# Last key tile of two heads in shared products, the last routing regrouped, and a tail in half batches

## The chip, the cores and the metric

One Trainium2 chip, of which the kernel uses one core. The metric is the time of one execution on the device in microseconds, the median of the runs shown.

## The reference

A post-norm layer on x of 4 batches x 512 tokens x 128 features, in float32. First causal attention with 16 heads whose keys and queries have 128 features and whose values have 8, a residual and a norm; then a mixture of 8 experts (hidden size 512), of which each token uses the best two, a residual and a norm.

```python
y = einsum('bnd,hde->bhne', x, Wkqv) + bkqv[None, :, None, :]
k, q, v = y[..., :128], y[..., 128:256], y[..., 256:]
A = softmax(where(tril, q @ k.T / sqrt(128), -inf))
x = layernorm(x + (A @ v).reshape(4, 512, 128) @ Wp + bp)
logits = ln(x, router_ln_scale, router_ln_bias) @ router_w.T + router_b
topw, topi = top_k(softmax(logits), 2);  topw = topw / sum(topw)
expert_e(x) = gelu(ln(x, ls_e, lb_e) @ W1_e.T + B1_e) @ W2_e.T + B2_e
x = layernorm(x + sum over the two chosen e of gate_e * expert_e(x))
```

## The kernel before

All five engines run hand-ordered programs and meet at semaphores. A "head" g here is one of the 64 pairs of batch and head, four batches of 16. The key and query weights are multiplied together ahead of the loop, so per head there is one matrix `m_all`; `fold(g)` forms t = M x for all 512 tokens. Products are in a 32-bit format of reduced precision, so x, t and the weights are split into a high and a low part, and `three` makes three products (high-high, high-low, low-high) for one.

**The attention loop.** Step k of TensorE does `row_scores(k + 1)` (only high parts, for the maxima of the rows), every fourth step `values` of four heads, `fold(k + 2)`, a piece of spare work for the batch before (projection, transposes, router, positions: table `MID`), and `scores(k)`. `scores` computes the scores transposed, keys by queries, for the four key tiles m = 0 to 3 of 128 keys; the causal mask leaves 512, 384, 256 and 128 query columns of them. To each it adds a shift by one more product: all-ones times `diag`, a diagonal matrix of minus the row's maximum. Key tiles 1 and 3 lie side by side in one bank of 512 columns and share one shift product of 512 (`T_AT`). Each head's `diag` has five blocks: four by query tile, and the last once more behind them, so that the one behind key tile 1 is that of key tile 3.

VectorE takes the row maxima (L768), forms t_lo (L759), and does the routing of the batch before. GpSimd turns the maxima of head k + 1 into shifts (L490, L492) and diagonals (L495, L496) in `spread_shift`, zeroes the triangles in head k - 1's probabilities by L478 (two instructions, of two tiles of 128 columns each), multiplies biases (`bias_product`, L466, steps 4 to 18) and sends routed rows by indirect DMA (`SENDS`, steps 27 to 34 and 43 to 50 one by one, 59 to 62 two at a time). ScalarE takes exp in two instructions, 512 columns (L627) and the other 768 (L628), into one of five buffers `p32`, and saves t_hi (L621) in one of TB = 3 buffers. TensorE waits for the first exp of head g - 1 before key tile 0 and for the second before key tile 1, since the scores use the same banks. The 8 loads of w1 rows, w1 columns and the clearing of the `slots` tensor go through SyncE's queue; the next load waits for VectorE's use of the last.

**The tile stage.** The routed rows lie in DRAM by expert in tiles of 128; `NK` = 39 tiles are worked off. For tile k: TensorE's first layer of k + 1, second layer of k - 2, transpose of tile k + 3 (L1295), transposes of k's hidden layer (L1369); VectorE adds the bias (L1055), forms the low part of the transposed tile (L1003), gates y of k - 2 (L1065). Between these stands the last batch's own tail, from its last values to its routing, by place: `TILE_PE`, `TILE_ACT` and `TILE_DVE` say ahead of or behind which piece of which tile. "J" is the router, "R1", "R2" compare and rank logits, "R3" keeps two, "R4" margins, "Q" counts positions on TensorE, "H" is tanh on ScalarE, "R5" slots, "R6" gates; "count", "experts" and "slots" form the last level of the table that says which rows a tile from 16 on has. GpSimd sends the last batch's rows after y of tile 2. SyncE fetches tile 16 when the table is there and these sends have landed.

**The end.** When all y rows are in DRAM, SyncE loads batches 0 and 2 and ScalarE's queue batches 1 and 3 (512 KB each, two rows per token). Per batch VectorE adds the two rows and takes the moments, GpSimd computes 1 / std (L526, L528), ScalarE normalises the four tiles (L739), SyncE stores.

Of the kernel before, what the change touches and what calls it, by code (L numbers as in the profile page):

```python
# [18 lines left out]
TB = 3  # L19
# [7 lines left out]
V_ALL_AT = 2 * TB * N + 2 * (JT + 1) * P + 4 * JT + 4 * JT + 3 * N // 2 + N + 8 * JT + H + NT * H + 2 * VC  # L27
# [71 lines left out]
def post_ln_layer(nc, x, xT_in, wkT_in, wqT_in, wv_in, wp_in, columns, rows, elb, w1, w1T_in, w2T_in, b2_in, out):  # L99
# [10 lines left out]
    with ctx:  # L110
# [97 lines left out]
        diag = [sb(f"diag{p}", [P, JT + 1, P], f32r, early) for p in range(2)]  # L208
# [38 lines left out]
        sT = ps_sT[:].rearrange("p a n -> p (a n)")[:, 0:SC]  # L247
# [63 lines left out]
        s_out = [sem(f"out{b}_stored") for b in range(B)]  # L311

# [14 lines left out]
        def dve_done(n):  # L327
# [10 lines left out]
        TILE_PE = {(0, "T"): ["P"], (1, "L1"): ["N"], (1, "T"): ["A"], (2, "L1"): ["C"], (3, "T"): ["G"], (4, "L1"): ["J"], (5, "T"): ["Q"]}  # L338
        TILE_ACT = {(1, "gelu"): ["A"], (3, "gelu"): ["G"], (4, "first"): ["Y"], (5, "gelu"): ["H"]}
        TILE_DVE = {(0, "y"): ["E"], (1, "first"): ["N"], (2, "first"): ["C", "S"], (2, "y"): ["Z"], (4, "h"): ["R1", "R2"], (5, "first"): ["R3", "R4"],  # L340
                    (5, "h"): ["R5"], (6, "h"): ["R6"], (8, "h"): ["count"], (9, "h"): ["experts"], (10, "h"): ["slots"]}
# [8 lines left out]
        def load_y(b):  # L350

            src = y_dram[2 * b * N:2 * (b + 1) * N, :].rearrange("(j p i) d -> p j (i d)", p=P, i=2)
            return y_in[:, b * JT:(b + 1) * JT, :, :].rearrange("p j i d -> p j (i d)"), src
# [3 lines left out]
        def _(sp):  # L357
# [57 lines left out]
            for b in (0, 2):  # L415
                sp.dma_start(*load_y(b)).then_inc(s_yin[b], 16)
            for b in range(B):
                sp.wait_ge(s_fin[b], 1)
                sp.dma_start(out[b].rearrange("(j p) d -> p j d", p=P), x_out[:, b, :, :]).then_inc(s_out[b], 16)
            for b in range(B):  # L420
                sp.wait_ge(s_out[b], 16)


        @block.gpsimd
        def _(pool):
# [45 lines left out]
            def mask_probabilities(g):  # L471
# [3 lines left out]
                for at in (0, 7 * P):  # L475
                    stride = 4 * P if at == 0 else P
                    view = p32[:, g % NP, at:at + 2 * stride].rearrange("p (a n) -> p a n", a=2)[:, :, 0:P]
                    ins = pool.affine_select(out=view, in_=view, compare_op=ALU.is_ge, fill=0.0, base=0,  # L478
                                             pattern=[[0, 2], [1, P]], channel_multiplier=-1)
# [976 lines left out]
```

## Time and profile before

| | |
|---|---|
| median of 3 runs | 450.6 us (450.04 to 451.18) |
| the profiled execution | 450.34 us |
| its span, from first to last instruction | 448.6 us |
| TensorE busy (share of the span), instructions | 402.6 us (90%), 2814 |
| TensorE weight loads | 336.4 us (75%), 2814 |
| VectorE | 310.2 us (69%), 1091 |
| GpSimd | 275.7 us (61%), 543 |
| ScalarE | 214.3 us (48%), 386 |
| mean granted TensorE clock | 0.975 of 2.4 GHz |

The span starts with the program's first instruction; what lies around it makes the rest of an execution's time. Engines are named PE (TensorE products), PEld (its weight loads), DVE (VectorE), ACT (ScalarE), POOL (GpSimd) and SP (SyncE); SPq is SyncE's DMA queue. A line number such as L1169 is a line of the kernel. What stands in brackets behind an instruction is how long its engine had been idle and for whose instruction it waited.

### The profile page before, as it was taken

How to read it: one execution, taken by the hardware profiler on the slowest of the kernel's cores; microseconds unless marked ns; L12 is line 12 of the kernel's file. 1: busy time of each engine (PE TensorE's matmuls, PEld its weight loads, DVE VectorE, ACT ScalarE, POOL GpSimd, SP SyncE). 2: the span in 40 equal slices, each digit the busy share in tenths (PEclk: the TensorE clock that was granted, in tenths of full speed). 3: DMA queues.
4: the chain of work that ended last, by engine and by line, in shares of the span. 5: the costliest groups of instructions: out<-in, count | busy, mean ns of one | idle time of the engine just before them, and what ended most of it. 6: DMA issues, size and time to landing. Idle time of an engine off the chain costs nothing.

```text
span 448.6 us, 9410 instructions
## 1 busy us (share of the span) xinstructions
PE 402.6 (90%) x2814; PEld 336.4 (75%) x2814; DVE 310.2 (69%) x1091; ACT 214.3 (48%) x386; POOL 275.7 (61%) x543
## 2 busy tenths in 40 slices
PE   4999998989999899999989999998899889999700
PEld 3787877777787778878777787876767779999600
DVE  7885879576857856565798556779548887776443
ACT  2464446455464544537434453654355445555304
POOL 4199476675675579767467966847825477444513
PEclk9999999999999999999999999999999999999955
DMA  8900455453920000000000013010220023210153
GB/s 268 324 20 1 151 172 182 163 195 131 298 74 0 2 19 13 20 0 2 2 6 14 21 64 92 0 49 14 71 53 26 27 78 103 77 51 31 41 187 94
DMA packets 30591, 35.22 MB, mean 79 GB/s; under 512 B 3008, under 2 KB 20704, under 8 KB 30544
## 3 DMA queue, kind: packets, MB, share of 16 engines
q1 hardware_dynamic: 26640, 27.83, 20.1%
q0 software_dynamic: 2272, 4.71, 3.1%
q10 hardware_dynamic: 1632, 2.10, 1.5%
q8 instruction: 24, 0.39, 0.4%
q14 instruction: 23, 0.19, 0.1%
HBM read 18.66 MB, written 15.96 MB: 77 GB/s over the span
## 4 chain that ended last, share of the span: by engine, by line
PE 69%; DVE 11%; POOL 7%; issue 6%; DMA 3%; ACT 2%; DVEq 1%; POOLq 0%; SPq 0%; ACTq 0%
PE ps_o L1182 8%; PE ps_sT L1169 7%; PE ps_sT L1129 7%; PE ps_sT L1130 7%; PE ps_sT L1128 6%; PE ps_rows L1144 6%; PE ps_sT L1359 6%; PE ps_t L1128 3%; PE ps_t L1129 2%; PE ps_t L1130 2%; PE ps_rows L1128 2%; DVE row_scratch L768 2%; PE ps_rows L1130 2%; PE ps_rows L1129 2%; POOL diag L495 2%
## 5 line engine op out<-in xcount | busy, mean ns | idle before, releaser
L768 DVE CUSTOM_DVE_ANT_0 row_scratch<-ps_rows,causal_row 128x256 bf16<-128x256 f32 (+3 forms) x256 | 110.3, 486 | 53.8 <-PE ps_rows L1144 52.9
L627 ACT ACTIVATE p<-ps_sT,p_bias 128x512 f32<-128x512 f32 x64 | 44.0, 687 | 111.9 <-PE ps_sT L1169 111.9
L478 POOL TENSOR_SCALAR_AFFINE_SELECT p<-p 128x256 f32<-128x256 f32 x128 | 51.3, 425 | 53.9 <-ACT p L628 53.1
L1129 PE MATMUL ps_sT<-t_lo,xt_hi 128*128 128x512 f32 (+3 forms) x256 | 82.0, 320 | 0.0
L1130 PE MATMUL ps_sT<-t_hi,xt_lo 128*128 128x512 f32 (+3 forms) x256 | 82.0, 320 | 0.0
L1128 PE MATMUL ps_sT<-t_hi,xt_hi 128*128 128x512 f32 (+3 forms) x256 | 81.3, 318 | 0.2 <-ACT p L627 0.2
L1169 PE MATMUL ps_sT<-diag,onesr 128*128 128x512 f32 (+1 forms) x192 | 72.3, 376 | 3.7 <-POOL diag L496 3.6
L495 POOL TENSOR_TENSOR diag<-ident,shift 128x512 fp32r<-128x512 f32 x64 | 67.1, 1048 | 5.0
L759 DVE SCALAR_TENSOR_TENSOR t_lo<-ps_t,t_bias,t_hi 128x512 fp32r<-128x512 f32 x64 | 47.8, 747 | 29.9 <-ACT t_hi L621 29.9
L621 ACT ACTIVATE t_hi<-ps_t,t_bias 128x512 fp32r<-128x512 f32 x64 | 44.0, 688 | 37.2 <-PE ps_t L1130 37.1
L628 ACT ACTIVATE p<-ps_sT,p_bias 128x768 f32<-128x768 f32 x64 | 57.2, 894 | 0.0
L545 POOL DMA_INDIRECT expert_rows<-y_s,z_in x39 | 37.3, 958 | 30.1 <-DVE y_s L1065 25.6
L1129 PEld LDWEIGHTS ps_sT<-t_lo,xt_hi 128*128 128x128 f32 x256 | 48.2, 188 | 7.0
L1128 PEld LDWEIGHTS ps_sT<-t_hi,xt_hi 128*128 128x128 f32 x256 | 48.4, 189 | 4.8 <-issue 0.8
L1130 PEld LDWEIGHTS ps_sT<-t_hi,xt_lo 128*128 128x128 f32 x256 | 48.3, 189 | 2.9
L1144 PE MATMUL ps_rows<-xt_hi,t_hi 128*128 128x512 f32 (+3 forms) x256 | 48.0, 309 | 1.1 <-DVE row_max L768 1.1
L1144 PEld LDWEIGHTS ps_rows<-xt_hi,t_hi 128*128 128x128 f32 x256 | 42.6, 188 | 4.3 <-ACT t_hi L621 1.5
L1359 PEld LDWEIGHTS ps_sT<-w_s,hT 128*128 128x128 f32 x312 | 40.4, 191 | 3.1
L1169 PEld LDWEIGHTS ps_sT<-diag,onesr 128*128 128x128 f32 x192 | 36.3, 189 | 8.6 <-POOL diag L496 6.1
L1359 PE MATMUL ps_sT<-w_s,hT 128*128 x312 | 41.1, 275 | 0.0
L1055 DVE TENSOR_TENSOR h_pre<-ps_rows,b_b 128x512 f32<-128x512 f32 x39 | 26.9, 691 | 17.9 <-PE ps_rows L1130 15.9
L1182 PE MATMUL ps_o<-p,v_all 128*32 128x128 f32 (+3 forms) x512 | 37.8, 436 | 0.0
(247 smaller groups left out, 723.5 us busy)
## 6 DMA issues: line engine op xcount, KB each, us to landing
slots<-z_lo SPq DMA_DIRECT2D x8, 1048.0 KB
z_in<-slots SPq DMA_DIRECT2D x39, 65.5 KB, 1.9
w_raw<-in_w1T SPq DMA_DIRECT2D x8, 256.0 KB, 2.8
w_rows<-in_w SPq DMA_DIRECT2D x8, 256.0 KB, 3.1
w_s<-in_w2T SPq DMA_DIRECT2D x8, 256.0 KB, 5.7
b_b<-hidden_biases SPq DMA_DIRECT2D x4, 512.0 KB, 3.7
slots<-z_hi SPq DMA_DIRECT2D x8, 196.5 KB
wkT<-in_wkT SPq DMA_DIRECT2D x4, 258.0 KB, 6.5
```

Of the source, the lines that this page charges most:

```text
L478: ins = pool.affine_select(out=view, in_=view, compare_op=ALU.is_ge, fill=0.0, base=0, pattern=[[0, 2], [1, P]], channel_multiplier=-1)
L495: pool.tensor_tensor(diag[q][:, 0:JT, :], ident_b, shift[:, q, :].unsqueeze(2).to_broadcast([P, JT, P]), ALU.mult)
L628: act.activation(p32[:, g % NP, N:SC], sT[:, N:SC], ACT.Exp, bias=p_bias[:], scale=float(D) ** -0.5).then_inc(s_exp, 1)
L759: dve.scalar_tensor_tensor(t_s[1][:, g % TB, :], ps_t[:], t_bias[:, head_of(g):head_of(g) + 1], t_s[0][:, g % TB, :].bitcast(f32), op0=ALU ...
L768: ins = dve.tensor_tensor_reduce(row_scratch[:, bk, at:at + n], ps_rows[:, bk, at:at + n], causal_row[:, N - n:N], 1.0, 2 * MASKED, ALU.ad ...
L1128: pe.matmul(dst, lhs[0], rhs[0], start=start, stop=False)
L1129: pe.matmul(dst, lhs[0], rhs[1], start=False, stop=False)
L1130: return pe.matmul(dst, lhs[1], rhs[0], start=False, stop=stop)
L1144: ins = pe.matmul(ps_rows[:, bk, at:at + (j + 1) * P], t_s[0][:, g % TB, j * P:(j + 1) * P], xt[0][:, b * N:b * N + (j + 1) * P], start=(a ...
L1169: ins = pe.matmul(sT[:, T_AT[m]:T_AT[m] + n], onesr[:], tiles[:, m * P:m * P + n], start=False, stop=True)
L1182: ins = pe.matmul(ps_o[a * VS:(a + 1) * VS, m * P:N], v_all[:, head_of(g), b * JT + m, :], p32[:, g % NP, T_AT[m]:T_AT[m] + w], start=(m = ...
L1359: ins = pe.matmul(y_bank[k % 2][:, 0:D], hT[:, k % 3, c * P:(c + 1) * P], w2_s[:, bass.ds(e, 1), c, :].rearrange("p a d -> p (a d)"), star ...
```

## The change

**Attention.** Key tile 3 is no longer computed in each head. An odd head computes it for itself and for the even head before it in products of 256 columns: the operand is two blocks of 128 columns out of neighbouring buffers of t (so TB = 4), and the shift product takes two blocks of a new `last_diag` of four. Key tile 1's shift product has 384 columns, and the scores now fill three banks whole, key tile 2 at the end of the third and the pair ahead of it. Exp is three instructions: even heads 512, 384 and 256 columns; odd heads 512, two blocks of 384 at once, and 128 for the even head's buffer. Masks: even heads two instructions (two tiles, one tile), odd heads three (two, two, one).

**Last routing.** The places of "Q", "H", "R3" to "R6" and of the table's three pieces are moved.

**End.** Each batch is loaded as two halves, one on each queue, in order of batches. ScalarE normalises tiles 0 and 1 of the last batch, VectorE tiles 2 and 3, and the last store is made in two.

```diff
-TB = 3
+TB = 4
-        diag = [sb(f"diag{p}", [P, JT + 1, P], f32r, early) for p in range(2)]
+        diag = [sb(f"diag{p}", [P, JT, P], f32r, early) for p in range(2)]
+        last_diag = sb("last_diag", [P, 4, P], f32r, early)
...
-        TILE_PE = {..., (4, "L1"): ["J"], (5, "T"): ["Q"]}
-        TILE_ACT = {..., (4, "first"): ["Y"], (5, "gelu"): ["H"]}
-        TILE_DVE = {..., (4, "h"): ["R1", "R2"], (5, "first"): ["R3", "R4"],
-                    (5, "h"): ["R5"], (6, "h"): ["R6"], (8, "h"): ["count"], (9, "h"): ["experts"], (10, "h"): ["slots"]}
+        TILE_PE = {..., (4, "L1"): ["J"], (4, "T"): ["Q"]}
+        TILE_ACT = {..., (4, "first"): ["Y"], (5, "first"): ["H"]}
+        TILE_DVE = {..., (4, "h"): ["R1", "R2", "R3", "R4"],
+                    (5, "first"): ["R5", "R6"], (7, "h"): ["count"], (9, "h"): ["experts"], (11, "h"): ["slots"]}
...
# SyncE, end
-            for b in (0, 2):
-                sp.dma_start(*load_y(b)).then_inc(s_yin[b], 16)
             for b in range(B):
+                sp.dma_start(*load_y(b, 0)).then_inc(s_yin[b], 16)
+            for b in range(B - 1):
                 sp.wait_ge(s_fin[b], 1)
                 sp.dma_start(out[b].rearrange("(j p) d -> p j d", p=P), x_out[:, b, :, :]).then_inc(s_out[b], 16)
+            sp.wait_ge(s_fin_half, 1)
+            sp.dma_start(last[:, 2:JT, :], x_out[:, LATE, 2:JT, :]).then_inc(s_out_half, 16)
+            sp.wait_ge(s_fin[LATE], 1)
+            sp.dma_start(last[:, 0:2, :], x_out[:, LATE, 0:2, :]).then_inc(s_out[LATE], 16)
...
# GpSimd
+                if g % 2 == 0:
+                    views = [mine[:, 0:8 * P].rearrange("p (a n) -> p a n", a=2)[:, :, 0:P], mine[:, 8 * P:9 * P].unsqueeze(1)]
+                else:
+                    views = [mine[:, 0:8 * P].rearrange("p (a n) -> p a n", a=2)[:, :, 0:P], mine[:, 7 * P:9 * P].rearrange("p (a n) -> p a n", a=2),
+                             before_it[:, 7 * P:8 * P].unsqueeze(1)]
...
# ScalarE
+                part(mine[:, 0:N], sT[:, 0:N]).then_inc(s_exp0, 1)
+                if g % 2 == 0:
+                    part(mine[:, N:N + 3 * P], sT[:, N:N + 3 * P])
+                    part(mine[:, 8 * P:SC], sT[:, m2_at:3 * N]).then_inc(s_exp, 1)
+                else:
+                    upper = sT[:, 2 * P:12 * P].rearrange("p (a n) -> p a n", a=2)[:, :, 2 * P:5 * P]
+                    part(mine[:, N:SC].rearrange("p (a n) -> p a n", a=2), upper)
+                    part(before_it[:, 7 * P:8 * P], sT[:, pair_at:pair_at + P]).then_inc(s_exp, 1)
...
-            for b in (1, 3):
-                act.dma_start(*load_y(b)).then_inc(s_yin[b], 16)
+            for b in range(B):
+                act.dma_start(*load_y(b, 1)).then_inc(s_yin[b], 16)
...
-                for j in range(JT):
+                for j in range(2 if b == LATE else JT):
...
# VectorE, end
+            dve.wait_ge(s_frstd, B)
+            for j in range(2, JT):
+                ins = dve.tensor_scalar(x_out[:, LATE, j, :], x_fin[:, LATE, j, :], mv[:, LATE, j, 0:1], rstd_f[:, LATE, j:j + 1], ALU.subtract, ALU.mult)
+            ins.then_inc(s_fin_half, 1)
...
# TensorE, scores
+                keys = [[w[:, b * N + m * P:b * N + (m + 1) * P] for w in xt] for m in range(JT)]
+                for m in range(JT - 1):
+                    n = (JT - m) * P
+                    at = m2_at if m == 2 else m * N
+                    if m == 1:
                         wait(pe, s_exp, g)
+                    three(sT[:, at:at + n], keys[m], [w[:, g % TB, m * P:N] for w in t_s], stop=False)
+                    if m == 0:
                         pe.wait_ge(s_diag, g + 1)
+                    if m == 2 and g % 2 == 1:
+                        pair = sT[:, pair_at:pair_at + 2 * P]
+                        three(pair.rearrange("p (a n) -> p a n", a=2), keys[3], [w[:, (g - 1) % TB:(g - 1) % TB + 2, 3 * P:N] for w in t_s],
+                              start=False, stop=False)
+                        pe.matmul(pair, onesr[:], last_diag[:, (g - 1) % 4:(g - 1) % 4 + 2, :].rearrange("p a n -> p (a n)"), start=False, stop=False)
+                    ins = pe.matmul(sT[:, at:at + n], onesr[:], tiles[:, m * P:N], start=False, stop=True)
```

## Rows read from the trace of the kernel before

**Rows 1.** Busy time by stretch: stretch, us, busy per engine (instructions), clock, DMA.
```profile
60.00:325.00 265.00, 257.12 (x1775) 209.87 (x1774) 184.34 (x682) 130.59 (x201) 181.57 (x385) 1.00 0.21 67
343.00:367.00 24.00, 20.51 (x150) 18.22 (x150) 20.97 (x79) 10.19 (x28) 13.10 (x15) 1.00 0.13 41
```

**Rows 2.** Timeline of one step (head 38): start us, us, engine, line, instruction.
```profile
202.71 0.69 ACT L627 ACTIVATE p<-ps_sT,p_bias 128x512 f32<-128x512 f32 x1 [1.79 <-PE ps_sT L1169]
...
203.30 0.89 ACT L628 ACTIVATE p<-ps_sT,p_bias 128x768 f32<-128x768 f32 x1
...
204.36 0.77 POOL L478 TENSOR_SCALAR_AFFINE_SELECT p<-p 128x256 f32<-128x256 f32 x2 [1.67 <-ACT p L628]
...
204.77 0.34 PE L1128 MATMUL ps_sT<-t_hi,xt_hi 128*128 128x384 f32 x1
...
205.29 0.22 PE L1128 MATMUL ps_sT<-t_hi,xt_hi 128*128 128x128 f32 x1
...
205.57 0.45 PE L1169 MATMUL ps_sT<-diag,onesr 128*128 128x512 f32 x1
...
205.86 0.28 PE L1128 MATMUL ps_sT<-t_hi,xt_hi 128*128 128x256 f32 x1
...
206.33 0.74 PE L1144 MATMUL ps_rows<-xt_hi,t_hi 128*128 128x512 f32 x4
...
206.67 0.40 POOL L496 TENSOR_TENSOR diag<-ident,shift 128x128 fp32r<-128x128 f32 x1
...
208.78 0.39 PE L1169 MATMUL ps_sT<-diag,onesr 128*128 128x512 f32 x1
```

**Rows 3.** Timeline of GpSimd in the setup.
```profile
4.07 0.29 POOL L452 TENSOR_SCALAR_AFFINE_SELECT ident<-ident 128x128 f32<-128x128 f32 x1 [0.16 <-POOL ident L451]
4.33 0.29 POOL L455 TENSOR_SCALAR_AFFINE_SELECT causal_row<-causal_row 128x128 bf16<-128x128 bf16 x1
```

**Rows 4.** Timeline, diagonals and their use: head 4, and head 16's wait.
```profile
37.11 0.40 POOL L496 TENSOR_TENSOR diag<-ident,shift 128x128 fp32r<-128x128 f32 x1
...
37.78 0.40 PE L1169 MATMUL ps_sT<-diag,onesr 128*128 128x512 f32 x1
...
98.05 0.50 PE L1169 MATMUL ps_sT<-diag,onesr 128*128 128x512 f32 x1 [1.53 <-POOL diag L496]
```

**Rows 5.** Timeline of VectorE and TensorE around head 59 of the last batch.
```profile
296.09 0.75 DVE L759 SCALAR_TENSOR_TENSOR t_lo<-ps_t,t_bias,t_hi 128x512 fp32r<-128x512 f32 x1 [2.02 <-ACT t_hi L621]
...
304.45 0.65 PE L1189 MATMUL ps_rows<-ident,o_s 128*128 128x128 f32 x4 [1.18 <-DVE row_max L768]
```

**Rows 6.** Timeline of TensorE, head 63.
```profile
323.67 0.50 PE L1169 MATMUL ps_sT<-diag,onesr 128*128 128x512 f32 x1 [0.62 <-POOL diag L496]
```

**Rows 7.** Timeline of the tile stage, all engines.
```profile
339.27 1.11 DVE L877 TENSOR_SCALAR z_lo<-xs,mv,rstd_z 128x128 f32<-128x128 f32 x4
...
342.94 0.19 DVE L883 TENSOR_TENSOR logits<-ps_o,rbias 128x32 f32<-128x32 f32 x1 [0.24 <-PE ps_o L1214]
...
352.68 0.98 POOL L539 DMA_INDIRECT slots<-z_lo,slot_i  x1 [6.04 <-DVE z_lo L938]
...
360.55 0.30 PE L1295 MATMUL ps_t<-ident,z_in 128*128 128x128 f32 x1 [1.36 <-DVE zT_lo L1003]
...
363.11 0.17 DVE L972 TENSOR_SCALAR tile_ei<-tile_e 128x23 int32<-128x23 f32 x1
...
365.13 2.56 SPq L386 DMA_DIRECT2D z_in<-slots  x3
...
366.42 0.48 PE L1128 MATMUL ps_rows<-w_hi,zT_hi 128*128 x1
```

**Rows 8.** The tail: busy time of one microsecond (last number GB/s), and the timeline.
```profile
430.00:431.00 1.00, 0.00 (x0) 0.00 (x0) 0.00 (x0) 0.00 (x0) 0.00 (x0) 0.50 1.09 387
...
432.27 0.69 DVE L1118 TENSOR_TENSOR x_fin<-y_in 128x512 f32<-128x512 f32 x1 [8.72 <-DMA y_in<-expert_rows]
...
442.51 1.65 ACT L739 ACTIVATE x_out<-x_fin,offset_f,rstd_f 128x128 f32<-128x128 f32 x4 [0.17 <-POOL offset_f L528]
```

More of the change, by code:

```diff
@@ L347, in tiles_of, with load_y @@
             return bk.rearrange("p (j n) -> p j n", j=JT)
-        def load_y(b):
-            src = y_dram[2 * b * N:2 * (b + 1) * N, :].rearrange("(j p i) d -> p j (i d)", p=P, i=2)
-            return y_in[:, b * JT:(b + 1) * JT, :, :].rearrange("p j i d -> p j (i d)"), src
+        def load_y(b, half):
+            t = b * JT + half * JT // 2
+            src = y_dram[2 * t * P:2 * (t + JT // 2) * P, :].rearrange("(j p i) d -> p j (i d)", p=P, i=2)
+            return y_in[:, t:t + JT // 2, :, :].rearrange("p j i d -> p j (i d)"), src
         @block.sync
@@ L494, in spread_shift @@
                 wait(pool, s_sT, g - 1)
-                pool.tensor_tensor(diag[q][:, 0:JT, :], ident_b, shift[:, q, :].unsqueeze(2).to_broadcast([P, JT, P]), ALU.mult)
-                pool.tensor_tensor(diag[q][:, JT, :], ident[:], shift[:, q, JT - 1:JT].to_broadcast([P, P]), ALU.mult).then_inc(s_diag, 1)
+                pool.tensor_tensor(diag[q][:], ident_b, shift[:, q, :].unsqueeze(2).to_broadcast([P, JT, P]), ALU.mult)
+                pool.tensor_tensor(last_diag[:, g % 4, :], ident[:], shift[:, q, JT - 1:JT].to_broadcast([P, P]), ALU.mult).then_inc(s_diag, 1)
             def both_rstd(b):
@@ L626, in exp, with part @@
                     act.wait_ge(s_pv, (g - NP) // 4 + 1)
-                act.activation(p32[:, g % NP, 0:N], sT[:, 0:N], ACT.Exp, bias=p_bias[:], scale=float(D) ** -0.5).then_inc(s_exp0, 1)
-                act.activation(p32[:, g % NP, N:SC], sT[:, N:SC], ACT.Exp, bias=p_bias[:], scale=float(D) ** -0.5).then_inc(s_exp, 1)
+                def part(out, scores):
+                    return act.activation(out, scores, ACT.Exp, bias=p_bias[:], scale=float(D) ** -0.5)
+                mine, before_it = p32[:, g % NP, :], p32[:, (g - 1) % NP, :]
+                part(mine[:, 0:N], sT[:, 0:N]).then_inc(s_exp0, 1)
[6 more added lines that the diff above has]
+                    part(before_it[:, 7 * P:8 * P], sT[:, pair_at:pair_at + P]).then_inc(s_exp, 1)
             def save_half(n):
```

34 lines of the change are left out of this document (13 added, 21 removed).

## The prediction

> **What bounds the kernel now.** I read the page's busy shares first, then the busy time by stretch, then a single step of the attention loop instruction by instruction, then each wait of TensorE, then the tile stage and the tail. The attention loop (60 to 325 us of the span and some steps before it) keeps TensorE busy 257.1 us of 265.0 at the full granted clock, 2.4 GHz; VectorE has 184.3 us and GpSimd 181.6 us in the same time [rows 1]. So a shorter row of products there is time gained, except in the few places where TensorE waits for another engine. In the step shown the reader is to take distances between starts, not durations, since the ends of pipelined products are modelled. Three products of 384 columns take 204.77 to 205.29, 0.173 us each; three of 128 columns take 205.29 to 205.57 and the shift product of 512 behind them 0.29; four of 256 take 205.86 to 206.33, 0.1175 each [rows 2]. A product of 128 columns thus costs what one of 256 does: 2.4 GHz would stream 128 columns in 0.053 us. This waste is what the change goes for. In the tile stage (343 to 367 us) VectorE is busy 20.97 of 24.0 us and TensorE 20.51 [rows 1]: VectorE's long routing jobs hold back the split of the next tile, for which TensorE waits (1.36 us once) [rows 7]. In the tail TensorE has ended, and a chain of loads, VectorE, GpSimd, ScalarE and the store sets the time.
>
> **Key tiles 1 and 3, TensorE.** Before, two heads spend 2 x (0.28 + 0.29) = 1.14 us on their six products of 128 and two shift products of 512. After, each shift product of key tile 1 has 384 columns, 2 x 0.173 = 0.346, and the odd head adds three products of 256 and a shift product of 256, 4 x 0.1175 = 0.47. Sum 0.816, saved 0.324 per pair, 32 pairs: 10.4 us. All other columns and products are as before. Unknown is only the operand of the new products, two blocks of 128 columns that lie 512 apart; from below 0.113 (the pace above), from above 0.29, the shift product of 512 in the same rows; I take 0.1175, as other operands of the same size run at it.
>
> The rule that speaks against this: the Trainium skill, "TensorE: Matmul & The Clock Gate", Back-to-back issue gap, gives for a sustained stream of weight loads and products about 81 ns at 128 columns. By that, the three small products would cost 0.24 and not 0.34 us (0.28 and the 0.06 by which the product behind them is late), and the saving would be 64 x 0.1 = 6 us less. The trace disagrees with the 81 ns: here the products of 128 stand 0.11 apart, so the sum keeps to the rows.
>
> **ScalarE.** Exp of 512 takes 0.69, of 768 0.89 [rows 2], so 0.2 per 256 columns and 0.29 fixed, of which about 0.1 overlaps with the next. Even heads now do 512, 384, 256: the last ends 0.09 later. Odd heads do 512, 768, 128: 0.29 later. The next head's key tile 1 waits for this end; it lies at 204.19 and the first product of 384 starts at 204.77, 0.58 us of cover. 0.29 is left. Cost nothing; if the cover were gone, each 0.1 us would be 3.2 us. Queued behind it are the mask on GpSimd and the save of t_hi, which is not wanted before TensorE's next fold.
>
> **GpSimd.** A pair of masks of 256 takes 0.77 [rows 2], one of 128 starts 0.26 before the next [rows 3]. Even heads go to 0.64 (half of 0.77 and 0.26), odd heads to 1.03 (0.77 and 0.26), so 0.13 more for two heads, and the odd one also starts 0.29 later. Its diagonals are ready at 207.07 and used at 208.78 [rows 2]: 1.7 us of cover in a plain step, so nothing there.
>
> **Where TensorE waits for others, the saving is lost.**
> (a) Start: GpSimd works without a break from the first diagonals; those of head 4 are ready at 37.51, used at 37.78 [rows 4]. Heads 0 to 3 would save 0.65, 0.27 can be had: 0.4 lost.
> (b) Weight preparation: at heads 8, 12, 16 and 20, where this comes in turn with the values, TensorE waits for GpSimd, which waits for a load that VectorE released (the longest, 1.53 us, at head 16) [rows 4]. The window holds scores of one pair: 0.32 lost each time, but the mask in it is an even one, 0.13 shorter: 0.2 x 4 = 0.8.
> (c) Batches 0 and 1, head 27 and 43: TensorE waits 1.18 us for VectorE's maxima behind routing work (the row shows the third such place); VectorE has been busy without a break since it waited for t_hi at 296.09 [rows 5]. That window holds one pair: 2 x 0.32 = 0.7 lost.
> (d) Last batch: the same chain goes on into GpSimd with two sends a step until head 63, where TensorE waits again [rows 6]. Three pairs of savings, 1.0, are lost, and GpSimd's masks in it (odd, even, odd) add 0.4.
> (e) After the last scores, values of the last four heads wait for head 63's masks: exp 0.29 later, mask 0.26 longer, nothing over it: 0.5.
> Attention: 10.4 - 0.4 - 0.8 - 0.7 - 1.4 - 0.5 = 6.6 us. Bounds: 3.5 (GpSimd behind in more places), 9.
>
> **Last routing.** Work is moved, not removed. VectorE does ranking, choice and margins of the last batch in one place after tile 4 and slots and gates ahead of tile 6's bias; its table pieces go from tiles 8, 9, 10 to 7, 9, 11, with a free tile between. TensorE's positions move up one tile and now wait for the choice: ranking starts at 342.94 [rows 7] and has about 2.5 us to go, TensorE would be there 1.2 us sooner; behind that wait stand the next first layer and the transposes, for which VectorE has no time anyway. Between 343 and 367 TensorE is idle 3.5 us [rows 1], all of it in such waits; spaced out, each piece fits into the slack of two tiles. Gain 3.5 - 1.2 = 2.3. Next limit: tile 16 needs the table, written at 363.3, and the last batch's sends, which start at 352.68 and end by 365.13, when SyncE fetches; TensorE's tile 14 starts at 366.42 [rows 7]. Gates come 3 us sooner, so the sends land near 362; the table stays at about 363.4, so the fetch can start 1.7 us sooner than at 365.13, while TensorE would be there 2.3 sooner. I take off 0.3, as the fetch of before had some room: 2.0 us, bounds 0 and 3.
>
> **End.** The four loads of 512 KB run side by side; batch 0's is awaited until 432.27, the engines moving 387 GB/s [rows 8]. Issued as halves on both queues in order of batches, batch 0 no longer shares with batch 1: 524 KB at 387 GB/s is 1.35 us sooner. VectorE then goes from batch to batch without a wait, as before. Last norm: ScalarE's four tiles take 1.65 at 0.39 a tile [rows 8]; two less save 0.78. VectorE's two (0.28 each, by four such in 1.11 [rows 7]) end before that. The second store carries half the bytes: 0.2 (0 to 0.4). The other store's issue fits between. Sum 2.3, bounds 0.8 and 2.8.
>
> The Trainium skill ("Trainium Kernel Development and Optimization", Key Constraints) says that queues share the same engines and that issuing from several only saves issue time. By it the halves gain nothing on the load; the sum would be 9.5 instead of 10.9.
>
> **Sum.** 6.6 + 2.0 + 2.3 = 10.9 us. The profiled execution took 450.34 us around its span of 448.6, the median of the runs shown is 450.6, so 439.7.
>
> **Rivals.**
> *GpSimd becomes the bound* in more of the loop: three masks in odd heads, and sends of batches 0 and 1. For: the small covers of (a), and (d). Against: 1.7 us in plain steps. It would take some 3 us more: 442.7. Chance 0.13.
> *Halves bring nothing*: both queues are served in turn, so all batches land late alike. For: loads side by side share now. Against: each queue's own order still puts batch 0 first. 1.35 us less: 441.1. Chance 0.1.
> *The routing move gives nothing*: TensorE's new wait for positions and tile 16's late fetch eat it: 441.7. Chance 0.15.
> *Pair products are slow*: the two-block operand streams at half pace. For: the trace has no operand of two blocks, so nothing shows its pace. Against: it has the columns, the weights and the memory of the others. At 0.173 each, 3 x 0.056 x 32 = 5.3 us go: 445. From 0.23 each on, 10.9 us are gone and the kernel is slower: 0.25 gives 3 x 0.1325 x 32 = 12.7, so 452.4. Chance of the first 0.04, of the second 0.04. That they eat the gain to within 0.3% of before: 0.02.
>
> **How the numbers follow.** Forecast 0.52 (439.7, within about 2 us). All cases but the slow pair products are faster by 4 us or more. Less than 0.3% either way, 1.35 us, is what a measurement of this kernel cannot tell from no change: 0.02. Faster 0.94, slower 0.04. The range goes up to 444.5, which takes in two of the rivals together (GpSimd and routing, 444.7, nearly), and down to 436.5: attention 8, tiles 3, end 2.8 is 13.8, 436.8.
>
> **What would show it.** Right: TensorE 2814 - 64 = 2750 products; starts of the pair products 0.117 apart; scores of even heads 0.40 us shorter and of odd ones 0.07 longer (0.47 less 0.397); ScalarE's 128-column exps of 0.4; waits for GpSimd at heads 8 to 20 longer by 0.2 each, at 63 by over 1; a wait of TensorE for VectorE's choice in tile 4 of about 1.2 and nearly none at tiles 8 to 13; 3.6 us from issue of the loads to VectorE's first sum, and two tiles of 0.87 us on ScalarE at the end. Wrong: pair products over 0.15 apart; TensorE waiting for exp ahead of key tile 1 in even heads; waits for diagonals in plain steps; batch 0 landing 5 us after its issue.

## The result and the profile after

The kernel after takes 445.85 us (median, 444.05 to 447.05) against 450.32 beside it: ratio 0.989, 95% interval 0.986 to 0.992. It is 4.5 us faster; 10.9 were forecast, and the range ended at 444.5. Its profiled execution took 447.05 us around a span of 445.2, against 448.6 before: 3.4 us in this pair.

What the change says it does is there. The page of the kernel after, engines (busy us, share, instructions):
```profile
PE 397.8 (89%) x2750; PEld 332.4 (75%) x2750; DVE 313.8 (70%) x1093; ACT 223.4 (50%) x448; POOL 280.2 (63%) x575
```
Timeline of TensorE in the kernel after, the scores of head 39 with the pair's products (start us, us, engine, line, instruction):
```profile
205.68 0.48 PE L1156 MATMUL ps_sT<-t_hi,xt_hi 128*128 128x512 f32 x1
...
207.03 0.34 PE L1158 MATMUL ps_sT<-t_hi,xt_lo 128*128 128x384 f32 x1
207.20 0.33 PE L1199 MATMUL ps_sT<-diag,onesr 128*128 128x384 f32 x1
207.38 0.28 PE L1156 MATMUL ps_sT<-t_hi,xt_hi 128*128 128x256 f32 x1
...
208.07 0.28 PE L1198 MATMUL ps_sT<-last_diag,onesr 128*128 128x256 f32 x1
208.19 0.28 PE L1199 MATMUL ps_sT<-diag,onesr 128*128 128x256 f32 x1
208.31 0.57 PE L1172 MATMUL ps_rows<-xt_hi,t_hi 128*128 128x512 f32 x2
```
The eight products of 256 columns go at (208.31 - 207.38) / 8 = 0.116 us, and the product behind the 384-column shift follows it by 0.18. From head 21 on, the steps (from the start of one head's scores to the next's) of an even head with nothing beside it are 0.36 us shorter on average than before, those of an odd head 0.08 longer: 0.27 a pair, not 0.324.

Where the gain went is read from one event at a time: its start before minus its start after. "Again" is a second profiled execution of the same kernel (run e1_again, span 442.1).

| stretch | forecast | after | again |
|---|---|---|---|
| setup, to head 0's scores | 0 | -1.13 | +0.19 |
| head 0's scores to head 63's | 8.5 | 5.78 | 5.90 |
| head 63 and the values of the last four | -1.9 | -2.94 | -1.41 |
| tiles, to tile 14 | 2.3 | 1.34 | 1.36 |
| step of tile 14 to 16 | -0.3 | -0.39 | -0.31 |
| loads, to VectorE's first sum | 1.35 | 0.74 | 0.73 |
| last norm and store, to the end | 0.98 | 0.0 | 0.0 |
| sum | 10.9 | 3.4 | 6.5 |

Two rows of it differ between two executions of one kernel, by 1.3 and 1.5 us. The setup's code is the same in all kernels; its first products (0.26 us each, eight in 2.09) reach full pace (0.15) near 10 us in the second execution and near 13 in the first. The other row is a wait. Timeline of TensorE at head 63, kernel after:
```profile
317.24 0.30 PE L1325 MATMUL ps_t<-ident,z_in 128*128 128x128 f32 x1 [0.65 <-DVE zT_lo L1027]
...
319.94 0.79 PE L1199 MATMUL ps_sT<-diag,onesr 128*128 128x512 f32 x1 [1.54 <-POOL last_diag L510]
320.54 0.52 PE L1156 MATMUL ps_sT<-t_hi,xt_hi 128*128 128x384 f32 x1
```
and busy time by stretch there (the number ahead of the DMA share is the granted clock):
```profile
317.00:320.00 3.00, 1.22 (x5) 0.68 (x5) 0.39 (x2) 1.32 (x4) 2.73 (x7) 0.98 0.07 22
320.00:323.00 3.00, 3.00 (x11) 2.90 (x12) 0.00 (x0) 0.00 (x0) 2.64 (x4) 0.50 0.13 42
```
Where [rows 6] waited 0.62 us, TensorE waits 1.54, for GpSimd, which was busy 2.73 of the 3 us. TensorE was busy only 1.22 of these 3 us, and behind that its clock is 0.50, 1.2 GHz, until 323; products of 384 stand 0.32 apart instead of 0.18. The same stretch in the second execution:
```profile
318.47 0.50 PE L1199 MATMUL ps_sT<-diag,onesr 128*128 128x512 f32 x1 [1.51 <-POOL last_diag L510]
318.81 0.34 PE L1156 MATMUL ps_sT<-t_hi,xt_hi 128*128 128x384 f32 x1
```
```profile
319.00:321.00 2.00, 2.00 (x15) 1.86 (x15) 0.00 (x0) 0.34 (x1) 1.68 (x3) 1.00 0.10 34
```
The wait is the same, the clock stays at 1.00 (2.4 GHz), and the rest of head 63 takes 1.5 us less.

The routing and the end, timeline of the kernel after (these answer to [rows 7, 8]):
```profile
343.69 0.18 PE L1253 MATMUL ps_o<-kept_before,ones_b 128*128 128x40 bf16 x1 [0.97 <-issue]
...
348.86 0.30 PE L1325 MATMUL ps_t<-ident,z_in 128*128 128x128 f32 x1 [0.95 <-DVE zT_lo L1027]
...
362.35 0.17 DVE L996 TENSOR_SCALAR tile_ei<-tile_e 128x23 int32<-128x23 f32 x1
...
365.38 0.33 PE L1325 MATMUL ps_t<-ident,z_in 128*128 128x128 f32 x1 [0.17 <-DMA z_in<-slots]
...
424.64 1.93 SPq L420 DMA_DIRECT2D y_in<-expert_rows  x4
424.66 2.01 ACTq L759 DMA_DIRECT2D y_in<-expert_rows  x4
428.87 0.69 DVE L1142 TENSOR_TENSOR x_fin<-y_in 128x512 f32<-128x512 f32 x1 [7.98 <-DMA y_in<-expert_rows]
...
438.89 0.20 POOL L542 TENSOR_TENSOR offset_f<-neg_mean,rstd_f 128x4 f32<-128x4 f32 x1
439.12 0.88 ACT L763 ACTIVATE x_out<-x_fin,offset_f,rstd_f 128x128 f32<-128x128 f32 x2 [0.17 <-POOL offset_f L542]
...
440.03 0.40 SPq L428 DMA_DIRECT2D out<-x_out  x1
```
ScalarE's last work is 0.88 us as forecast, and the last store is issued 4.2 us earlier than before (444.2 to 440.0). The span ends only 3.4 earlier: 5.2 us behind the store's issue instead of 4.4. But from the start of GpSimd's last operation it is 448.6 - 442.28 = 6.3 before and 445.2 - 438.89 = 6.3 after. What fills that time stands in the view of line 110, where the program ends. In the kernel before (duration in ns, at us):
```profile
L110 POOLq DRAIN  x1: 6133/6133/6133, 442.2 to 442.2; - x1
L110 SPq DRAIN  x1: 13/13/13, 446.7 to 446.7; - x1
```
and after:
```profile
L110 POOLq DRAIN  x1: 6135/6135/6135, 438.9 to 438.9; - x1
L110 SPq DRAIN  x1: 13/13/13, 442.5 to 442.5; - x1
```
This drain stands behind an engine's own program; past it, all engines wait for one another (a semaphore each at 445.2). SyncE, which waits for the stores to land, is through at 446.7 and 442.5, 1.9 and 2.7 us ahead of the span's end. GpSimd's drain takes 6.13 us, to 448.4 and 445.0, and the span ends 0.2 behind it.

### The profile page after: what moved, and what is told of

It is laid out like the page before. It is cut to its first block, busy times and chain, and to the rows that moved or that the text cites. A ratio compares the mean times of both kernels' runs of the same rounds, so it can differ in the third digit from the quotient of the medians.

```text
span 445.2 us, 9382 instructions
## 1 busy us (share of the span) xinstructions
PE 397.8 (89%) x2750; PEld 332.4 (75%) x2750; DVE 313.8 (70%) x1093; ACT 223.4 (50%) x448; POOL 280.2 (63%) x575
## 4 chain that ended last, share of the span: by engine, by line
PE 63%; DVE 13%; POOL 8%; issue 7%; ACT 4%; DMA 3%; DVEq 1%; SPq 0%; POOLq 0%; ACTq 0%
PE ps_o L1212 8%; PE ps_sT L1156 6%; PE ps_sT L1158 6%; PE ps_sT L1199 6%; PE ps_sT L1157 6%; PE ps_rows L1172 5%; PE ps_sT L1389 5%; PE ps_t L1156 3%; ACT p L642 3%; POOL p L492 3%; DVE row_scratch L792 2%; PE ps_t L1157 2%; PE ps_t L1158 2%; POOL diag L509 2%; PE ps_rows L1156 2%
## 5 line engine op out<-in xcount | busy, mean ns | idle before, releaser
L642 ACT ACTIVATE p<-ps_sT,p_bias 128x512 f32<-128x512 f32 (+2 forms) x192 | 104.4, 615 | 100.7 <-PE ps_sT L1199 100.4
L492 POOL TENSOR_SCALAR_AFFINE_SELECT p<-p 128x256 f32<-128x256 f32 (+1 forms) x160 | 55.5, 376 | 45.9 <-ACT p L642 45.2
L1156 PE MATMUL ps_sT<-t_hi,xt_hi 128*128 128x256 f32 (+2 forms) x224 | 76.6, 342 | 0.2 <-ACT p L642 0.2
L1158 PE MATMUL ps_sT<-t_hi,xt_lo 128*128 128x256 f32 (+2 forms) x224 | 74.1, 331 | 0.0
L1157 PE MATMUL ps_sT<-t_lo,xt_hi 128*128 128x256 f32 (+2 forms) x224 | 73.8, 329 | 0.0
L1199 PE MATMUL ps_sT<-diag,onesr 128*128 128x512 f32 (+2 forms) x192 | 66.2, 345 | 5.0 <-POOL last_diag L510 4.9
L1156 PEld LDWEIGHTS ps_sT<-t_hi,xt_hi 128*128 128x128 f32 x224 | 42.5, 190 | 4.8 <-issue 0.6
L1157 PEld LDWEIGHTS ps_sT<-t_lo,xt_hi 128*128 128x128 f32 x224 | 42.6, 190 | 4.3
L1158 PEld LDWEIGHTS ps_sT<-t_hi,xt_lo 128*128 128x128 f32 x224 | 42.5, 190 | 2.9
L700 ACT ACTIVATE zT_hi<-ps_t 128x128 fp32r<-128x128 f32 x39 | 10.8, 278 | 41.6 <-PE ps_t L1325 41.6
```

The source lines that it names most:

```text
L642: return act.activation(out, scores, ACT.Exp, bias=p_bias[:], scale=float(D) ** -0.5)
L1156: pe.matmul(dst, lhs[0], rhs[0], start=start, stop=False)
L1157: pe.matmul(dst, lhs[0], rhs[1], start=False, stop=False)
L1158: return pe.matmul(dst, lhs[1], rhs[0], start=False, stop=stop)
L1199: ins = pe.matmul(sT[:, at:at + n], onesr[:], tiles[:, m * P:N], start=False, stop=True)
```

## The experiments

Ratios are to the kernel before on the same chip, with 95% intervals; medians in us. "Changed" is the kernel after, 0.989 and 445.85 us. The experiments ran on several chips, with medians of the kernel before from 449.7 to 450.95; where a kernel is called so much faster than the changed one, that is the difference of the medians, and by the ratios it is up to 0.8 us less.

**The same kernel again.**

> The changed kernel once more, to see what of its trace comes back. Theory: two things in its profiled execution belong to the kernel, the stretch at half the clock in the scores of head 63 (320 to 323.2 us, after TensorE's waits of 0.65 and 1.54 us) and the full price of weight preparation; its late clock rise in the setup (about 13 us against about 11 in the kernel before, 1.13 us of span) does not, and the median gain stays at 4 to 5 us. Rival: the half clock at head 63 is a chance of that one execution; then it is gone here with about 1.5 us of the span.

446.0 (443.8 to 446.7), 0.989 [0.987, 0.992]. Of the six times two are near 443.9 and four at 446.0 or more. The first theory was half wrong: the waits of 0.62 and 1.51 us are the kernel's, the half clock is not in every execution. Weight preparation, the other half, cost 0.2 us in the first execution and nothing in this one. The gain of the stretch to head 63 repeats within 0.12 us.

**The three parts alone**, each as the lines of the change's diff that belong to it, on the kernel before.

> Only the attention part (256-column products of the last key tile, four time-wise buffers, three exponents and the split triangles); routing and end as in the kernel before. My prediction had 6.6 us faster for it. Theory after the two traces: 10.4 us gross was too much, since a pair saves 0.27 to 0.29 us and not 0.324, the even steps next to a division on VectorE save nothing, and head 63 loses 1.5 us to the clock; so 2 to 3.5 us faster than before. Rival: the part does give 6 us or more alone, and it is the other two parts that lose against it.

447.8, 0.993 [0.990, 0.995]: 3.0 us. Its trace has the wait (1.54 us) and the half clock.

> Only the last batch's routing moved (positions ahead of the sixth tile's products, slots and gates in one block, table pieces at tiles 7, 9, 11). The prediction had 2.0 us faster; the two traces show 1.3 us from the first layer of tile 6 to that of tile 14 and 0.4 us given back at tile 15. Theory: 0.8 to 1.5 us faster. Rival, as forecast: 2.0 us. Second rival: nothing, since the gathers that follow wait for the same transfers.

450.1, 0.998 [0.997, 1.000]: 0.7 us. In the trace tile 14's first layer comes 1.33 us closer to tile 4's than before, and 0.42 of it is gone at tile 16.

> Only the end (half batches of the returned rows on both queues, last batch's final norm shared with VectorE, its store in two). The prediction had 2.3 us (1.35 load, 0.78 norm, 0.2 store); the two traces show 0.74 of load, 0.8 of norm and 0.8 us lost behind the last store's issue. Theory: 0.7 to 1.6 us faster. Rival: the loss behind the last store is a chance of one execution, and the end gives 1.5 to 2.3 us.

450.1, 0.999 [0.998, 1.001]: 0.7 us by the medians, which the interval does not tell from nothing; by its trace 0.65 from the loads to the end. 3.0 + 0.7 + 0.7 = 4.4, the whole: as far as these intervals tell, the parts don't disturb each other, and each is smaller than forecast.

**The sends of the third batch.** Two edits on the changed kernel:
```diff
-SENDS |= {16 * (B - 2) + 27 + _n: (B - 2, [2 * _n, 2 * _n + 1]) for _n in range(JT)}
+SENDS |= {16 * (B - 2) + 27 + _n: (B - 2, [_n]) for _n in range(JT)}
...
             mask_probabilities(G - 1)
+            for n in range(JT, 2 * JT):
+                send_rows(B - 2, n)
             late_rstd()
```


> The changed kernel with one thing moved: in heads 59 to 62 GpSimd issues one send of the third batch's rows a step instead of two, and the other four go behind the triangles of head 63. Theory: the matrix of head 63 comes 1.9 us (two sends of 0.95) earlier, so TensorE's wait of 1.5 us there goes, and with it the half clock that followed in two of three profiled executions; the values of the last four heads no longer wait behind it. Some 2 us faster than the changed kernel in its median (444.0), and spread less. Rival: the first gathered rows of tiles 8 and later now land later and the wait moves into the tile stage; then no gain at tile 14 and after, though head 63 ends earlier.

443.0 (442.4 to 443.5), 0.983 [0.981, 0.985]: 2.9 us faster than the changed kernel, and the times lie within 1.0 us. Timeline of TensorE at head 63 in it:
```profile
317.02 0.50 PE L1200 MATMUL ps_sT<-diag,onesr 128*128 128x512 f32 x1 [0.16 <-POOL last_diag L510]
```
The stretch "head 63 and the values" loses 0.07 us instead of 1.41 or 2.94, and nothing comes back at tile 8 or later. So the two sends a step were the cause of the wait. The clock stays at 1.00 there in this trace and in the four others with the sends late; with the wait it fell in five of eight.

**The division first.**
```diff
+                for name, b in MID_AT.get(k, []):
+                    if name in ("O0", "O1"):
+                        divide_by_sums(b, int(name[1]), spare_bank)
                 if k + 2 < G:
                     save_t_lo(k + 2)
...
-                    if name in ("O0", "O1"):
-                        divide_by_sums(b, int(name[1]), spare_bank)
-                    elif name == "C":
+                    if name == "C":
```


> The changed kernel with VectorE's division of the attention sums put ahead of the lower half of the folded head in the steps that have both. Theory: in steps 10, 18, 26, 34, 42, 50 and 58 TensorE's row scores wait for that division, which frees the spare bank, so the shorter scores of an even head gain nothing there; with the division first, 0.2 to 0.35 us come back in each of the seven, 1.5 to 2.4 us at head 63. Rival: the lower half comes later by the two divisions and TensorE waits for that instead, so nothing changes.

444.4, 0.987 [0.984, 0.989]. Timeline of the changed kernel at head 34, TensorE and VectorE:
```profile
183.76 0.75 DVE L783 SCALAR_TENSOR_TENSOR t_lo<-ps_t,t_bias,t_hi 128x512 fp32r<-128x512 f32 x1
...
184.81 0.49 DVE L812 TENSOR_TENSOR sa<-ps_rows,o_inv 128x128 f32<-128x128 f32 x2
...
184.97 0.28 PE L1199 MATMUL ps_sT<-diag,onesr 128*128 128x256 f32 x1
...
185.36 0.84 PE L1172 MATMUL ps_rows<-xt_hi,t_hi 128*128 128x512 f32 x4
```
and of this kernel:
```profile
182.53 0.49 DVE L812 TENSOR_TENSOR sa<-ps_rows,o_inv 128x128 f32<-128x128 f32 x2
...
182.93 0.74 DVE L783 SCALAR_TENSOR_TENSOR t_lo<-ps_t,t_bias,t_hi 128x512 fp32r<-128x512 f32 x1
...
183.44 0.28 PE L1200 MATMUL ps_sT<-diag,onesr 128*128 128x256 f32 x1
183.56 0.75 PE L1173 MATMUL ps_rows<-xt_hi,t_hi 128*128 128x512 f32 x4
```
In the changed kernel the row scores start 0.39 behind the last shift product, where 0.12 is plain, once the division (end 185.3) has freed the bank. The step from head 34's scores to head 35's took 4.24 us before, 4.25 changed, 3.86 here; steps 18 and 50 likewise (3.92, 3.86). Steps 10, 26, 42 and 58 did not move (5.57 at 26 as in the changed kernel, 5.56): that half of the theory falls. There TensorE waits for VectorE's maxima, 1.47 us, as in [rows 5] with 1.18. The three steps together are worth 1.1 us.

Both kernels show why the bank was shut. From the start of step 34's scores, the division ended at 2.27 us and the row scores began at 2.56 in the kernel before: the bank had been free for 0.29. In the changed one ScalarE, with an odd head's longer exp ahead of it, starts t_hi 0.25 later, VectorE's t_lo and the division behind it come 0.12 later (end 2.40), while TensorE, with the scores shortened, would come at 2.16, as it does with the division first.

**The last store whole.**
```diff
             sp.wait_ge(s_fin_half, 1)
-            sp.dma_start(last[:, 2:JT, :], x_out[:, LATE, 2:JT, :]).then_inc(s_out_half, 16)
             sp.wait_ge(s_fin[LATE], 1)
-            sp.dma_start(last[:, 0:2, :], x_out[:, LATE, 0:2, :]).then_inc(s_out[LATE], 16)
+            sp.dma_start(out[LATE].rearrange("(j p) d -> p j d", p=P), x_out[:, LATE, :, :]).then_inc(s_out[LATE], 16)
```

> The changed kernel with the last batch stored whole, once both engines have its norm, instead of in two halves 0.55 us apart. In four traces the time from the issue of the last store to the end of the span is 4.4 us with whole stores and 5.15 to 5.2 us with the split one. Theory: the split store itself costs 0.7 us behind its issue, so this one is 0.6 us faster than the changed kernel. Rival: what costs is that the last store comes so soon behind the third batch's (1.0 us instead of 2.2), which still holds the queue; then nothing changes.

444.5 (443.4 to 447.0), 0.987 [0.984, 0.989]; its span ends 5.2 us behind the store's issue (438.94 to 444.1), as with the split one, and 6.35 behind the start of GpSimd's last operation. Its median is 1.3 us below the changed kernel's, with times that spread over 3.6, so the medians settle nothing; the trace says that splitting was not the cause. The rival, that the third store came too close, was not right either: further down one issued 0.5 us behind it needs only 3.3.

**Half batches alone**, on the kernel before, with the change's `load_y`.
```diff
-            for b in (0, 2):
-                sp.dma_start(*load_y(b)).then_inc(s_yin[b], 16)
+            for b in range(B):
+                sp.dma_start(*load_y(b, 0)).then_inc(s_yin[b], 16)
```
and the same on ScalarE's queue with `load_y(b, 1)`.

> The kernel before with only the returned rows loaded in half batches on both queues. The prediction had 1.35 us. The traces of the whole change show 0.74 us for the first sum on VectorE. Theory: 0.6 to 0.8 us faster than before, all of it ahead of the first sum. Rival: 1.35 us as forecast, with the difference lost to something else in the whole change.

449.75, 0.998 [0.997, 0.999]: 0.8 us. From the loads' issue to the first sum it is 4.21 us, against 4.97 before: 0.76.

**GpSimd busy for longer.**
```diff
             for b in range(B):
                 last_rstd(b)
+            pool.tensor_tensor(std_z[:], var_eps[:, LATE, :], neg_half[:], ALU.pow)
```


> The changed kernel with one more power on GpSimd (into a scratch tile, 1.0 us) behind its last offset; no store waits for it. In ten traces the span ends 6.28 to 6.36 us after the start of GpSimd's last operation, whatever the stores do (4.4 us after the last one's issue in the kernels with the old norm, 5.15 in those with the shared one). Theory: GpSimd's end sets the end of the execution, so this kernel is 1.0 us slower than the changed one, and its span ends some 6.3 us after the added power. Rival: the last store sets it, and nothing changes.

447.3 (444.9 to 448.1), 0.992 [0.989, 0.994]: 1.5 us slower than the changed kernel by the medians, with the forecast 1.0 inside the spread. The trace is sharper. Its timeline:
```profile
436.52 1.02 POOL L605 TENSOR_TENSOR std_z<-var_eps,neg_half 128x4 f32<-128x4 f32 x1
...
437.51 0.41 SPq L428 DMA_DIRECT2D out<-x_out  x1
```
and its span:
```profile
core 0: 443.7 us, clock 0.974
```
The stores are as they were, 5.2 us would end it at 442.7; it ends 6.2 us behind the issue, and 443.7 - 437.54 = 6.2 behind the end of GpSimd's added work (6.1 in the changed kernel: 445.2 - 439.09). Its drain, 6.13 us in the others, is recorded from the last offset on and takes 7.09.

**GpSimd out of the last norm.**
```diff
             for b in range(B):
                 act.wait_ge(s_offset, b + 1)
-                for j in range(2 if b == LATE else JT):
+                for j in range(1 if b == LATE else JT):
+                    if b == LATE - 1 and j == 2:
+                        act.wait_ge(s_fmv, B)
+                        act.activation(rstd_z[:, 0, :], var_eps[:, LATE, :], ACT.Sqrt).then_inc(s_std, 1)
...
-            dve.wait_ge(s_frstd, B)
-            for j in range(2, JT):
+            dve.wait_ge(s_std, 1)
+            link(dve.reciprocal(rstd_f[:, LATE, :], rstd_z[:, 0, :]))
+            dve.tensor_tensor(offset_f[:, LATE, :], neg_mean[:, LATE, :], rstd_f[:, LATE, :], ALU.mult).then_inc(s_offset, 1)
+            for j in range(1, JT):
```
The run also leaves out the last batch's two operations on GpSimd, stores that batch whole, and has ScalarE take one square root into a scratch tile ahead of the norms.

> The changed kernel with the last batch's deviation taken by ScalarE (a square root in the midst of the third batch's norm) and VectorE (its reciprocal, the offset and three of the four norm tiles), so that GpSimd ends with the third batch's offset, 1.8 us earlier; one last store. Theory (GpSimd's end sets the end): the span ends 6.3 us after that offset or 4.4 us or less after the last store, whichever is later, 1.0 to 1.8 us faster than the changed kernel. Rival (the last store sets it): the store is issued 0 to 0.3 us earlier and the gain is no more than that.

443.1 (442.4 to 444.6), 0.983 [0.981, 0.986]: 2.7 us faster by the medians, of which the end explains 1.8. Timeline and span:
```profile
434.96 0.20 POOL L539 TENSOR_TENSOR offset_f<-neg_mean,rstd_f 128x4 f32<-128x4 f32 x1
...
437.44 0.45 SPq L426 DMA_DIRECT2D out<-x_out  x1
```
```profile
core 0: 441.3 us, clock 0.977
```
The end is 441.3 - 435.16 = 6.1 us behind GpSimd's end again, and now 3.9 behind the store. The store can't have been what the others waited for.

**Sends and division together.**

> The changed kernel with both edits of the third round, the third batch's sends moved and the division first. Theory: the two add up, 3.0 us and some 1.1 us (0.37 in each of steps 18, 34 and 50): about 4 us faster than the changed kernel, some 442 us. Rival: the earlier head 63 meets VectorE or GpSimd there, and the sum is less than 3.5 us.

443.0 (442.0 to 443.3), 0.982 [0.980, 0.984]: 2.8 us faster than the changed kernel, not more than the sends alone. In the trace head 0 to head 63 gains 0.75 us more than with the sends alone, and the setup loses 0.48, as it does by chance. The number is the rival's, its mechanism is not seen (the wait at head 63 is 0.17); that the two add up in the median is not shown.

**The last table piece one tile earlier.**
```diff
-                    (5, "first"): ["R5", "R6"], (7, "h"): ["count"], (9, "h"): ["experts"], (11, "h"): ["slots"]}
+                    (5, "first"): ["R5", "R6"], (7, "h"): ["count"], (9, "h"): ["experts"], (10, "h"): ["slots"]}
```

> The changed kernel with the last piece of the tile table (slots) at the tenth tile's turn on VectorE instead of the eleventh. Theory: the fetch of the rows of tile 16 waits for that piece, so with it 2 us earlier the 0.3 to 0.4 us given back at tile 16 stay won: 0.4 us faster than the changed kernel, read in the trace as equal steps from tile 14 to 18. Rival: the fetch waits for the sends or for a free buffer, and the step at tile 16 stays.

444.7, 0.988 [0.986, 0.991], as changed. The wait for gathered rows at tile 16 did go, but VectorE, with two pieces one behind the other, is late ahead of tile 13:
```profile
360.40 0.30 PE L1325 MATMUL ps_t<-ident,z_in 128*128 128x128 f32 x1 [0.72 <-DVE zT_lo L1027]
```
From tile 4 to 16 the gain over before is 0.45 us, where the change has 0.94. By the trace, the free tile between the pieces, which the change put there, is worth more than the earlier table.

**All together**, with one and with two batches off GpSimd. The first has the sends late, the division first, the last norm without GpSimd and the table piece earlier. The second adds, for the third batch too, the square root on ScalarE amid the norm of the batch ahead, and on VectorE
```diff
+                if b == LATE:
+                    dve.wait_ge(s_std, 1)
+                    link(dve.reciprocal(rstd_f[:, LATE - 1, :], rstd_z[:, 0, :]))
+                    dve.tensor_tensor(offset_f[:, LATE - 1, :], neg_mean[:, LATE - 1, :], rstd_f[:, LATE - 1, :], ALU.mult).then_inc(s_offset, 1)
                 link(moments(b, tiles))
```
The third is the second with the table piece back at tile 11.

> Everything that helped: sends late, division first, the last batch's norm without GpSimd, the table piece earlier. Theory: the gains add up from 443.0 (sends and division) by 1.8 to 2.0 us for GpSimd's earlier end and 0.3 for the table: 440.5 to 441. The span ends 6.1 us after the end of GpSimd's last operation. Rival: head 63, the tile stage and the end share slack, and it stays above 442.

440.8 (439.1 to 441.2), 0.978 [0.976, 0.980], as forecast, though not in each term: the earlier table piece, put down for 0.3 us gained, leaves 0.6 us gained from tile 4 to 16, where the kernels without it have 0.94 to 1.1. The span ends 6.1 us behind GpSimd's end, 3.9 behind the store.

> The same with the third batch's deviation off GpSimd too, so GpSimd ends with the second batch's offset, 2.2 us earlier still. VectorE gets 0.25 us more. Theory: now the last store sets the end, at some 3.0 to 3.8 us after its issue (landing alone takes 2.2 to 2.3 us), so it is 0 to 0.6 us faster than the one before it. Rival: GpSimd's end still sets it, and it gains 2 us; or the store needs 3.86 us after its issue as before, and nothing is gained, 0.2 us lost.

439.1 (438.8 to 440.0), 0.976 [0.974, 0.977]. GpSimd and the last store in it, and its span:
```profile
430.38 0.20 POOL L539 TENSOR_TENSOR offset_f<-neg_mean,rstd_f 128x4 f32<-128x4 f32 x1
...
435.04 0.45 SPq L426 DMA_DIRECT2D out<-x_out  x1
```
```profile
core 0: 438.3 us, clock 0.977
```
The view of line 110:
```profile
L110 POOLq DRAIN  x1: 6133/6133/6133, 430.3 to 430.3; - x1
L110 SPq DRAIN  x1: 13/13/13, 438.0 to 438.0; - x1
```
It ends 7.7 us behind GpSimd's last operation and 3.3 behind the store's issue. GpSimd's drain, as long as ever, is over at 436.5, and SyncE, back from the store at 438.0, is now the last: here the store sets the end. At the end of the kernel this is worth 0.64 us against the run before. By that, the store of the kernel before would have allowed 444.2 + 3.3 = 447.5, and GpSimd held it to 448.6.

> The kernel of the run before (sends late, division first, last two batches without GpSimd in their norm) with the table piece back at the eleventh tile. Theory: the wait of 0.72 us at tile 14 goes and the one of 0.17 us at tile 16 comes back, 0.45 us faster between tiles 4 and 18: a median of 438.7. Rival: with head 63 earlier, the fetch of tile 16 is late by as much again, and nothing changes.

440.1 (438.9 to 440.9), 0.977 [0.974, 0.979]. The trace does what the theory says: from tile 4 to 16 1.06 us gained instead of 0.53, the span 437.8 is the shortest of all. The median is not below that of the run before; the two intervals overlap, and which of the two is faster stays open. Both beat before by 10 to 11 us and the changed kernel by some 6.

## Why the prediction was wrong

Of the 10.9 us forecast, the second execution of the changed kernel gains 6.5. It lacks 2.6 in the attention loop up to head 63, 1.0 in the routing, 0.6 at the loads and 1.0 at the end; head 63 lost 0.5 less than forecast. An execution in which the clock falls lacks 1.5 more, and a late setup can take another 1.3. The steps one by one:

**What bounds the kernel**: right. In plain steps the shorter scores of an even head come back in full as a shorter step; nearly all of the gain is there.

**Pair products**: the mechanism right (0.116 apart, the two-block operand costs nothing extra), the term 0.05 too high: 0.27 to 0.28 us a pair, as the even head gave 0.36 (forecast 0.40) and the odd one took 0.08 (0.07). By 32 pairs 1.6 us less. The Trainium skill's 81 ns ("TensorE: Matmul & The Clock Gate", Back-to-back issue gap) would have made it 0.12 a pair; the trace disagrees with that here too.

**ScalarE and GpSimd in plain steps**: right, no wait for exp or diagonals there. But the longer exp of an odd head was priced at nothing, with t_hi "not wanted before TensorE's next fold"; VectorE wants it sooner, and the division behind it came 0.12 us later. *GpSimd becomes the bound* did not come in the loop; it came at the end of the kernel.

**(a), (b), (c)**: the places were right, the list was not complete. The step that failed is "in the few places where TensorE waits for another engine": I read only the waits that the trace had. In steps 18, 34 and 50 it had none, since the division had freed the bank 0.29 us ahead of TensorE; a TensorE that comes some 0.36 us sooner, with the division 0.12 later, finds it shut. 1.1 us, shown by moving the division. In steps 10 and 58, beside 26 and 42 of (c), the saving turned into a longer wait for VectorE's maxima: 0.6 us, by the step lengths; no run took these apart. (a) cost 0.6 (0.4 forecast), (c) 0.5 (0.7), and (b) 0 to 0.2 (0.8): the steps of heads 8, 12, 16 and 20 gain 1.2 and 1.4 us in the two executions, where four plain even ones gain 1.4. Sum: 8.5 - 1.6 - 1.1 - 0.6 - 0.2 + 0.2 + 0.7 = 5.9, and 5.8 to 5.9 came.

**(d), (e), head 63**: the wait right (1.54 us against 0.62, plus 0.15 at the transpose ahead of it), and the 1.4 to 1.9 us. Missed was that behind such waits the granted clock may fall to 0.50, 1.2 GHz: 1.5 us more in some executions.

**Last routing**: the step that failed is "Gain 3.5 - 1.2 = 2.3". The new wait for VectorE's choice is 0.97 (1.2 forecast), but waits of 0.95, 0.17 and 0.42 for VectorE's split stay ahead of tiles 8, 10 and 12, where nearly none was forecast. 1.34 to tile 14 instead of 2.3, and 0.3 to 0.4 given back at tile 16, as forecast: 0.9 to 1.05 instead of 2.0.

**End**: "batch 0 no longer shares with batch 1" was mis-sized: 0.74 to 0.76 us instead of 1.35. From the loads' issue to the first sum the engines moved about 0.9 MB (1.2 before), not the 0.52 of batch 0 alone: by the stretches of one microsecond, 27, 195, 368 and 384 GB/s. The halves issued next still share. The rule cited against it (the Trainium skill, "Trainium Kernel Development and Optimization", Key Constraints) was misread: it is on issuing from several queues, which both kernels do, and the edit changes the order in which they serve the batches. So "the halves gain nothing on the load" didn't follow from it, and the 0.8 us of the run of that edit alone doesn't speak against it. The shared norm's 0.78 is there on ScalarE (1.65 to 0.88 us), and it did not reach the end, nor did the 0.2 of the store: the step that failed is that the store ends the kernel. GpSimd did, before and after, with the 6.13 us of its drain behind its last operation. The view of line 110 in the trace of before, or the time from each engine's last instruction to the span's end, would have told it.

**The rivals**: none of them came as written. *The routing move gives nothing* took half of its price, *halves bring nothing* half, and what together made the range too low (the division, the end, the clock) was in none.

## What to carry to other kernels

When work on the critical engine gets shorter, list what was just in time for it and not only what it waits for already: each resource that comes free less than the saved time ahead of its next use is a new wait. At the end of a kernel look at every engine's last instruction, its drain too, against the span's end, over two kernels if there are two; the one with a constant distance sets it. A wait of TensorE may cost its clock as well, 1.5 us here on top of the wait, so read the granted clock behind each long wait, over several executions.

## What the runs showed of the hardware

- The span ended 6.1 to 6.2 us behind the end of GpSimd's last operation in 15 of 17 traces, all but the two that freed it earliest; behind the last store's issue 3.3 us were enough. In all 17, GpSimd closes with a drain of 6.13 to 6.14 us (7.09 where work was added), the other engines with 0.01 to 0.91 in the changed kernel. Why it takes so long no run shows; all these kernels issue indirect transfers from GpSimd, and none was run without.
- Behind two waits of TensorE at head 63, 0.62 to 0.66 and 1.51 to 1.57 us long, its granted clock fell to 0.50 (1.2 GHz) for about 3 us in five of eight traces (after, e2_attention, e6_divide_first, e7_one_last_store, e12_slots_earlier) and stayed at 1.00 in three (e1_again, e9_gpsimd_longer, e10_no_gpsimd_in_last). With shorter ones (0.50 to 0.53 and 0.61 to 0.66, or 0.23 to 0.24 and 0.16 to 0.18) it stayed there in all nine others. A short wait is no safeguard, though: in two of these (e8_halves_only at 343.6 us, e13_both_and_one_off at 336.6) it fell to 0.50 for 3.4 us in the tile stage, 2.5 us behind a wait of 0.79 that the others have too and pass at 1.00. Nor does a long one always cost it: the 1.17 to 1.48 us for VectorE's maxima at step 58 never did. The Trainium skill ("TensorE: Matmul & The Clock Gate", Part 1: The HAM clock gate) states that the array runs at 1.2 GHz when idle; the traces agree, and show that the same wait doesn't bring it there each time. Which difference between two executions decides it, no run shows.
- The setup of one and the same code takes up to 1.3 us more or less, by when its products leave half pace (the granted clock of these rows reads 1.00 throughout).
